# A transformer block on eight cores: the opening's stacks and factors made in parts, and half of the second group's stacks placed behind the second chunk's maxima

## The chip, the cores and the metric

One Trainium2 chip, eight cores, one program on all of them. The batch of 16 sequences is split over the cores, two sequences to each; every core holds all the weights, and no core talks to another. The metric is the device time in microseconds of the slowest core.

## The reference

x is (16, 1024, 256) in float32. One block of attention and one feed-forward block, each between layer norms and with a residual:

```python
x = x + layernorm(attention(layernorm(x)))     # 16 heads of 16, causal softmax, W_qkv, W_out with biases
x = x + layernorm(ffn(layernorm(x)))           # relu(x W1q^T + b1) W2q^T + b2

def quantize(W):                               # W1q, W2q
    gamma = mean(abs(W))
    return clip(round(W / (gamma + 1e-5)), -1, 1)
```

## The kernel before

Everything on a core is written by hand for five instruction streams: TensorE (PE), VectorE (DVE), ScalarE (ACT), GpSimd (POOL) and SyncE (SP, which issues nearly all DMAs). The order is a list of items; each engine walks through the same list and executes the items that are its own, in that order, and waits on semaphores for the others. Four segments follow one another: "opening" prepares the first sequence, "first" does its attention while the second sequence is prepared, "last" does the second sequence's attention beside the first's feed-forward, "closing" ends the second's. The opening's list is written out (OPENING, L333); the other three are laid out by PLAN (L110), which gives each item a slot. A slot is one score product "st" with its exponential; a (group, chunk) unit has 16 slots for chunk 0 and 32 for chunk 1.

**Attention.** Sixteen heads are taken in four groups of four, and 1024 queries in two chunks of 512. Products need more than bfloat16 gives, so q and k are split into three bfloat16 terms HI, MID and LO, made from one product "qk": ScalarE rounds it to HI, VectorE forms the rest, ScalarE rounds that to MID, and "ql" subtracts to give LO. PAIRS lists the six products of terms that are kept. They become one matmul of depth 96: the tile qst holds the six query terms of 16 rows each above one another, kst the six key terms, for a slot g % 2. Filling them takes 12 DMAs of 64 KB per group and chunk (six for q, six for k); these are the "stacks", issued by stack_part (L850). A thirteenth small one sets three rows of qst to zero. Rows 96 to 127 of both tiles hold constant factors, made by GpSimd ("factors") and copied over the tiles by VectorE ("spread", L1199 on); with them the causal mask and the row maxima come out of the same product.

**Maxima.** Softmax needs each row's maximum before the exponentials. Items ("s", g, u) multiply a block of scores on TensorE (L1458) into a bank of ring_d, and VectorE reduces it to pm (L1223). Eleven units belong to chunk 0, 27 to chunk 1. When a chunk's units are done, "split" turns the maxima into three bfloat16 terms, TensorE transposes them, VectorE copies them to nmT (L1250, item "nm"), and SyncE sends nmT into three rows of qst (stack_max, L932). Only then can TensorE make the scores "st" of that chunk (L1421), which ScalarE turns into probs (L1130), GpSimd masks, and TensorE multiplies with v into acc (L1437, "pv").

**SyncE's order.** In the opening: x, the weights, seven and ten of the first group's stacks for the two chunks (GpSimd issues the other five and two), the first chunk's stack_max, then the second group's stacks for chunk 0. In the first segment, for each group g: with g = 0 the next sequence's x is loaded first (load_x); then stack(g + 1, chunk 1), stack_max(g, chunk 1), stack_max(g + 1, chunk 0), and stack(g + 2, chunk 0). The variable "before" tells how many of the thirteen stacks of chunk 1 go ahead of stack_max(g, chunk 1): six with g = 1, all thirteen with the other groups.

**Warm products.** Items "warm" are matmuls of the identity into a bank that nobody reads (L1400); WARM gives their numbers.

**The feed-forward weights.** W1 and W2 are loaded in the opening; ScalarE sums their absolute values ("gsum"), TensorE and VectorE make gamma, and GpSimd quantises in pieces from slot 21 of the first segment on ("quant"). v is made by four products of two tiles each; VectorE adds the bias into vst, and GpSimd copies the groups into v ("vcopy").

## Time and profile before

| | us |
|---|---|
| median of 3 runs (lowest, highest) | 421.68 (421.57, 422.31) |
| the profiled execution | 422.92 |
| its span, on the slowest core | 421.4 (all cores: 418.3 to 421.4) |
| busy: PE, DVE, ACT | 380.1 (90%), 326.4 (77%), 267.0 (63%) |
| busy: POOL | 180.0 (43%) |

The span runs from the first to the last instruction of the slowest core. A busy share is an average over stages with different limits, so the rows further down are taken from stretches. The rows of a timeline tell when an instruction began, how long it took, and in brackets how long its engine had stood idle before it and who released it. A chain of work is followed back from the last instruction, at each step to what released it.

### The profile page before, as it was taken

Reading aid. Unit: us, or ns where it says so; the run is one execution under the profiler, and the core shown is the slowest. Engines: PE = TensorE matmul, PEld = TensorE weight load, DVE = VectorE, ACT = ScalarE, POOL = GpSimd, SP = SyncE. Lnnn points to the kernel's source line nnn. Section 1 sums busy time; section 2 is a strip of 40 time slices with the busy share of each in tenths; the row PEclk is TensorE's granted clock in tenths of the full one; section 3 lists DMA queues with packets and bytes.
Section 4 is the critical chain, followed back from the end, with each engine's and each line's share of the span. In section 5 each row is a group of like instructions: output and inputs, shape, how many; then the busy total and the mean of one; then the engine's idle time right before and its main releaser. Section 6 shows DMA issues by size and latency. Waiting matters only on the chain.

```text
span 421.4 us, 10914 instructions; the slowest of 8 cores (418.3 to 421.4 us)
## 1 busy us (share of the span) xinstructions
PE 380.1 (90%) x2943; PEld 234.7 (56%) x2943; DVE 326.4 (77%) x705; ACT 267.0 (63%) x586; POOL 180.0 (43%) x274
## 2 busy tenths in 40 slices
PE   5687888998999999899999899999999998788991
PEld 5675634443356565544574356666567652287891
DVE  2868897899999868798878899888688856466663
ACT  0554056766976786676758786755566748648761
POOL 4791215286885624402214743114362435424342
PEclk9697999999999999999999999999999999998997
DMA  6844162022012002202310211023101000100011
GB/s 175 216 108 92 59 157 44 0 78 79 30 62 70 1 14 78 67 2 90 108 62 0 77 41 40 3 79 121 61 2 51 2 3 2 52 2 0 3 51 50
DMA packets 27826, 23.49 MB, mean 56 GB/s; under 512 B 6474, under 2 KB 27402, under 8 KB 27770
## 3 DMA queue, kind: packets, MB, share of 16 engines
q1 hardware_dynamic: 27418, 22.34, 18.1%
q0 software_dynamic: 352, 0.46, 0.6%
q8 instruction: 28, 0.46, 0.5%
q14 instruction: 28, 0.23, 0.2%
HBM read 7.74 MB, written 2.10 MB: 23 GB/s over the span
## 4 chain that ended last, share of the span: by engine, by line
PE 58%; DVE 10%; SPq 10%; issue 7%; POOL 6%; DMA 4%; ACT 4%; ACTq 0%; DVEq 0%; POOLq 0%
PE acc L1437 13%; PE ring_d L1458 11%; PE ring_a L1421 11%; SPq L862 8%; PE ring_a L1552 5%; PE facc L1567 4%; PE ring_d L1381 3%; PE ring_d L1514 3%; DVE stats L1345 2%; POOL rstd L1071 2%; PE facc L1458 2%; DVE pm L1223 2%; ACT probs L1130 2%; DMA qst<-nmT 2%; PE ring_d L1498 2%
## 5 line engine op out<-in xcount | busy, mean ns | idle before, releaser
L1130 ACT ACTIVATE probs<-ring_a 128x512 f32<-128x512 f32 (+3 forms) x384 | 167.7, 494 | 82.4 <-PE ring_a L1421 81.5
L1223 DVE TENSOR_REDUCE pm<-ring_d 128x1 f32<-128x512 f32 (+3 forms) x256 | 158.0, 654 | 20.2 <-PE ring_d L1458 19.0
L1421 PE MATMUL ring_a<-qst,kst 99*128 99x512 bf16 (+3 forms) x384 | 118.2, 327 | 7.0 <-ACT probs L1130 3.6
L1458 PE MATMUL ring_d<-kst,qst 96*128 96x512 bf16 (+4 forms) x484 | 92.7, 277 | 6.8 <-DVE rest L1283 2.1
L1057 POOL TENSOR_SCALAR_AFFINE_SELECT probs<-probs 128x512 f32<-128x512 f32 x64 | 42.5, 666 | 88.1 <-ACT probs L1130 84.8
L1437 PE MATMUL acc<-probs,v 128*17 128x512 f32 (+3 forms) x768 | 77.5, 490 | 0.1
L1458 PEld LDWEIGHTS ring_d<-kst,qst 96*128 96x128 bf16 (+1 forms) x484 | 37.2, 97 | 50.7 <-issue 39.0
L1421 PEld LDWEIGHTS ring_a<-qst,kst 99*128 99x128 bf16 x384 | 35.5, 97 | 47.1 <-issue 35.5
L1567 PE MATMUL facc<-w2T,h_hi 128*128 128x256 f32 x128 | 31.0, 324 | 3.5 <-DVE h_lo L752 3.0
L1223 DVE TENSOR_REDUCE pm<-facc 128x1 f32<-128x512 f32 (+3 forms) x48 | 31.4, 653 | 3.3 <-PE facc L1458 3.0
L730 ACT ACTIVATE r<-ring_a,b_col 128x256 f32<-128x256 f32 x54 | 22.6, 468 | 16.9 <-PE ring_a L1552 16.7
L1068 POOL TENSOR_SCALAR var<-mv 128x2 f32<-128x2 f32 (+1 forms) x20 | 6.7, 333 | 61.7 <-DVE mv L1352 61.6
L752 DVE TENSOR_TENSOR h_lo<-r,h_hi 128x512 fp32r<-128x512 f32 x32 | 24.5, 764 | 5.9 <-ACT h_hi L744 5.7
L1437 PEld LDWEIGHTS acc<-probs,v 128*17 128x17 f32 x768 | 14.5, 96 | 21.7 <-issue 17.0
L1567 PE MATMUL facc<-w2T,h_lo 128*128 128x256 f32 x128 | 25.8, 283 | 0.0
L1567 PEld LDWEIGHTS facc<-w2T,h_hi 128*128 128x128 f32 x128 | 21.2, 194 | 8.3 <-issue 6.9
L1345 DVE BATCH_NORM_STATS2 stats<-y 128x6 f32<-128x256 f32 x48 | 17.9, 416 | 4.6 <-POOL y L765 3.0
L1458 PE MATMUL facc<-kst,qst 96*128 96x128 bf16 (+4 forms) x92 | 18.3, 277 | 3.1 <-DMA qst<-qc 2.0
L1400 PE MATMUL ring_a<-ident_bf 128*128 128x128 bf16 x205 | 18.8, 261 | 2.3 <-POOL ident_bf L992 2.3
L1071 POOL TENSOR_TENSOR rstd<-var,half_neg 128x2 f32<-128x2 f32 (+1 forms) x22 | 20.6, 938 | 0.0
L1567 PEld LDWEIGHTS facc<-w2T,h_lo 128*128 128x128 f32 x128 | 20.1, 193 | 0.0
L742 POOL CAST h_hi<-r 128x512 fp32r<-128x512 f32 x16 | 10.6, 665 | 20.9 <-ACT r L730 13.7
(176 smaller groups left out, 605.4 us busy)
## 6 DMA issues: line engine op xcount, KB each, us to landing
qst<-qc SPq DMA_DIRECT2D x93, 64.0 KB, 3.0
kst<-kc SPq DMA_DIRECT2D x92, 64.0 KB, 2.9
xin<-x SPq DMA_DIRECT2D x4, 512.0 KB, 6.2
xin<-x SPq DMA_DIRECT2D x2, 1024.0 KB, 6.2
out<-y SPq DMA_DIRECT2D x3, 512.0 KB, 3.0
y<-L_ffn_W SPq DMA_DIRECT2D x1, 1024.0 KB, 8.6
vst<-L_attn_W_qkv SPq DMA_DIRECT2D x6, 128.0 KB, 5.2
hat_y<-L_ffn_W SPq DMA_DIRECT2D x1, 512.0 KB, 10.5
```

The lines of the kernel that those rows point to most:

```text
L730: op = nc.scalar.activation(dst, src, ACT.Relu, bias=bias)
L752: ops.tensor_tensor(h_lo[:, u % HB, :, :], r[:, u % RB, :, :], h_hi[:, u % HB, :, :].bitcast(F32), ALU.subtract).then_inc(h_lo_done, 1)
L862: eng.dma_start(dst, src[heads, term, cols]).then_inc(done, 16)
L1057: nc.gpsimd.affine_select(out=diag, in_=diag, compare_op=ALU.is_ge, fill=0.0, base=0, pattern=[[0, GROUP], [1, P]], channel_multiplier=-1) ...
L1071: nc.gpsimd.tensor_tensor(rstd[:, e, 0:t], var[:, e, 0:t], half_neg[:, 0:t], ALU.pow).then_inc(ln_sems["rstd"][k], 1)
L1130: nc.scalar.activation(probs[seg.buffer(g, s) % PT][:, j, columns(s, off)], bank[:, off:BANK], ACT.Exp, scale=SCALE).then_inc(a_taken, 1)
L1223: nc.vector.tensor_reduce(pm[:, k0 // BANK, i, js[0]:js[-1] + 1], bank[:, 0:w * len(js)].rearrange("p (j w) -> p j w", w=w), AX_X, ALU.max ...
L1345: op = nc.vector.bn_stats(stats[:, e, i, :], src[:, t0 + i, :])
L1421: nc.tensor.matmul(bank[:, off:BANK], kst[g % 2][0:ROWS, j, P * kt:P * (kt + 1)], qst[g % 2][0:ROWS, c, j, off:BANK], start=True, stop=Tru ...
L1437: mm = nc.tensor.matmul(acc[QUAD * j:QUAD * j + HD + 1, off:BANK], v[:, kt, GROUP * (g % NG) + j, 0:HD + 1], probs[seg.buffer(g, s) % PT][ ...
L1458: mm = nc.tensor.matmul(bank[:, n * w + x0:n * w + x1], qst[g % 2][0:rows, i // CT, j, P * (i % CT):P * (i % CT + 1)], kst[g % 2][0:rows, ...
L1567: mm = nc.tensor.matmul(facc[:, D * t:D * (t + 1)], h[:, u % HB, i, P * t:P * (t + 1)], w2T[:, f, :], start=(f == 0 and n == 0 and t == 0) ...
```

## The change

- **Stacks in parts.** The first group's stacks are no longer issued when all three terms are done. Each waits for its own term (first_stacks): eight per chunk on SyncE, with HI first and LO last, and four per chunk, the MID terms, on GpSimd.
- **Factors in parts.** Instead of one copy over all four tiles, VectorE copies only the first group's tiles, chunk by chunk; ScalarE copies the second group's, chunk 0 in the opening and chunk 1 in the first segment. Their readers wait for the part.
- **Loads.** W_qkv's v part is loaded ahead of the k and q part of the second half; W1 stands behind the first chunk's stacks on SyncE, W2 and both feed-forward biases behind the first chunk's stack_max. Each has a semaphore of its own.
- **The opening's order.** The second chunk's layer norm moves behind the first chunk's q and k. The second chunk's products run between the first chunk's maxima. Only six of the 27 maxima units of chunk 1 remain in the opening; 21 go to slots 0 to 13 of the first segment. The paired warm products between those units go, and the warm numbers change. ScalarE runs one Exp on a constant at its start.
- **v and gamma.** ScalarE copies the opening's four v products (VectorE added the bias before); GpSimd adds the bias when it fills v, group 0 in the opening, the others at slots 16, 30 and 50. gsum and gamma move to slots 2 to 16.
- **SyncE later.** "before" is now six of thirteen everywhere except for the first segment's group 2, and load_x stands behind the remaining stacks.

```diff
-HW_STACKS = 7
-HW_STACKS_1 = 10
+SYNC_STACKS = (((2, 0), (4, 0), (5, 0), (0, 1), (3, 1), (4, 1), (0, 0), (2, 1)),) * 2
+POOL_STACKS = (((3, 0), (1, 0), (5, 1), (1, 1)),) * 2
...
+WHOLE_STACKS = (("first", 2),)
...
-WARM = (75, 30, 40, 36, 2)
+WARM = (112, 8, 96, 12, 24, 16)
...
-        ("scores", 0, 1): (-4, 9, 8, 13),
+        ("scores", 0, 1): (0, 13, 13, 14),
...
-        ("qk", 1): (10, 13, 26, 28),
+        ("qk", 1): (13, 14, 26, 28),
...
-        ("vcopy", -1): (-20,),
+        ("spread", 1, 1): (6, 9),
+        ("gsum", 0): (2,),
+        ("gsum", 1): (12,),
+        ("gsum", 2): (14,),
+        ("gsum", 3): (15,),
+        ("gamma",): (16,),
+        ("vcopy", -3): (16,),
+        ("vcopy", -2): (30,),
+        ("vcopy", -1): (50,),
...
-    ("X", "norm1", 0), ("factors",), ("X", "norm", 0), ("X", "bn", 1), ("X", "mom", 1), ("X", "rstd", 1),
-    ("xT", 0, 0), ("lo", "xT", 0, 0), ("wsplit", 2), ("xT", 0, 1), ("wsplit", 1), ("stack", 0), ("X", "norm1", 1),
-    ("X", "norm", 1), ("lo", "xT", 0, 1), ("spread",), ("warm", 1), ("qk", 0, 0, 0), ("lo", "qk", 0, 0, 0), ("wosplit",),
-    ("stack", 1), ("qk", 0, 0, 1), ("lo", "qk", 0, 0, 1), ("ql", 0, 0, 0), ("ql", 0, 0, 1),
-    ("xT", 1, 0), ("lo", "xT", 1, 0), ("xT", 1, 1), ("lo", "xT", 1, 1), ("warm", 2), ("qk", 0, 1, 0),
-    ("lo", "qk", 0, 1, 0), ("qk", 0, 1, 1), ("lo", "qk", 0, 1, 1), ("ql", 0, 1, 0), ("ql", 0, 1, 1), ("v", 0), ("v", 1), ("v", 2), ("s", 0),
-    ("s", 1), ("s", 2), ("s", 3), ("s", 4), ("s", 5), ("s", 6), ("s", 7), ("s", 8), ("s", 9), ("s", 10),
-    ("warm", 3), ("split", 4, 0), ("nm", 4, 0), ("gsum", 0), ("gsum", 1), ("s0", 0), ("s0", 1), ("s0", 2), ("gsum", 2),
-    ("s0", 3), ("v", 3), ("s0", 4), ("vcopy", 0), ("warm", 4), ("s0", 5), ("warm", 4), ("s0", 6), ("warm", 4), ("s0", 7),
-    ("vcopy", 1), ("warm", 4), ("s0", 8), ("gamma",), ("warm", 4), ("s0", 9), ("vcopy", 2), ("warm", 4), ("s0", 10),
-    ("warm", 4), ("s0", 11), ("warm", 4), ("s0", 12), ("warm", 4), ("s0", 13), ("warm", 4), ("s0", 14), ("warm", 4),
-    ("s0", 15), ("warm", 4), ("s0", 16),
+    ("X", "norm1", 0), ("factors",), ("X", "norm", 0),
+    ("xT", 0, 0), ("lo", "xT", 0, 0), ("xT", 0, 1), ("lo", "xT", 0, 1), ("warm", 1), ("X", "bn", 1), ("X", "mom", 1),
+    ("X", "rstd", 1), ("spread", 0, 0, 1), ("qk", 0, 0, 0), ("lo", "qk", 0, 0, 0), ("qk", 0, 0, 1), ("spread", 0, 0, 0),
+    ("lo", "qk", 0, 0, 1), ("ql", 0, 0, 0), ("ql", 0, 0, 1), ("stack", 0), ("X", "norm1", 1), ("X", "norm", 1), ("wsplit", 2),
+    ("warm", 2), ("xT", 1, 0), ("lo", "xT", 1, 0), ("xT", 1, 1), ("lo", "xT", 1, 1), ("spread", 0, 1, 1), ("spread", 0, 1, 0),
+    ("wsplit", 1), ("warm", 3), ("qk", 0, 1, 0), ("s", 0), ("s", 1), ("qk", 0, 1, 1), ("lo", "qk", 0, 1, 0), ("s", 2),
+    ("lo", "qk", 0, 1, 1), ("s", 3), ("ql", 0, 1, 0), ("s", 4), ("ql", 0, 1, 1), ("stack", 1), ("warm", 5), ("v", 0), ("spread", 1, 0, 1), ("s", 5),
+    ("s", 6), ("s", 7), ("s", 8), ("v", 1), ("spread", 1, 0, 0), ("wosplit",), ("s", 9), ("s", 10), ("warm", 4), ("split", 4, 0),
+    ("nm", 4, 0), ("s0", 0), ("s0", 1), ("v", 2), ("s0", 2), ("s0", 3), ("s0", 4), ("v", 3), ("vcopy", 0), ("s0", 5),
...
-                eng.wait_ge(factors_spread, 4)
+                eng.wait_ge(factors_spread[slot], 2 * (c + 1))
                 eng.dma_start(qst[slot][ROW_MAX:ROWS, c, :, :], zeros).then_inc(done, 16)
                 return
             n, w = divmod(n, 2)
@@ -861,6 +876,32 @@
             dst, src = ((qst[slot][rows, c, :, :], qc), (kst[slot][rows, :, cols], kc))[w]
             eng.dma_start(dst, src[heads, term, cols]).then_inc(done, 16)
+        def first_stacks(eng, seg, c, stacks, done):
+            waited = set()
+            for n, w in stacks:
+                term = PAIRS[n][w]
+                if (term, w) not in waited:
+                    if term == HI:
+                        eng.wait_ge(hi_done, seg.done("hi", "qk", 0, c, w))
+                    elif term == MID:
+                        eng.wait_ge(qm_done, seg.done("ql", "ql", 0, c, w))
+                    else:
+                        eng.wait_ge(ql_done, seg.done("ql", "ql", 0, c, w))
+                    eng.nop(nofuse=True)
+                    waited.add((term, w))
+                stack_part(eng, 0, c, 2 * n + w, done)
+        def spread(slot, c, w):
+            src = (query_factors, key_factors)[w]
+            if w == 0:
+                dst = qst[slot][ROW_MAX:P, c, :, :].rearrange("p j (n f) -> p (j n) f", f=P)
+                return [(dst, src.unsqueeze(1).to_broadcast([P - ROW_MAX, dst.shape[1], P]))]
+            dst = kst[slot][ROW_MAX:P, :, BANK * c:BANK * (c + 1)].rearrange("p j (n f) -> p j n f", f=P)
+            src = src.unsqueeze(1).unsqueeze(1).to_broadcast([P - ROW_MAX, GROUP, CT, P])
+            return [(dst, src)]
...
-                    if not has_c:
-                        load_x(seg, range(CH))
                     for g in range(NG):
                         if g < NG - 1 or has_a:
-                            before = STACKS // 2 if g == 1 else STACKS
+                            before = STACKS if (seg.name, g) in WHOLE_STACKS else STACKS // 2
                             stack(seg, g + 1, 1, 0, before)
                         stack_max(seg, g, 1)
                         if g < NG - 1 or has_a:
                             stack(seg, g + 1, 1, before, STACKS)
                             if g == 0 and has_c:
                                 load_residual(seg.ib - 1)
+                            if g == 0 and not has_c:
+                                load_x(seg, range(CH))
                             stack_max(seg, g + 1, 0)
...
-                    load_weights()
-                    stack(seg, NG, 0, 0, HW_STACKS)
-                    stack(seg, NG, 1, 0, HW_STACKS_1)
+                    load_qkv(2, v_loaded)
+                    load_qkv(1, qkv_loaded)
+                    load_bias(sp, 1, qkv_loaded)
+                    sp.dma_start(raw_o, w_out.rearrange("(k p) f -> p k f", p=P)).then_inc(o_loaded, 16)
+                    sp.dma_start(bo_row[:, :], b_out.partition_broadcast(P)).then_inc(o_loaded, 16)
+                    sp.dma_start(bv_row[:, :], b_qkv[2 * D:3 * D].partition_broadcast(P)).then_inc(o_loaded, 16)
+                    first_stacks(sp, seg, 0, SYNC_STACKS[0], first_stacked[0])
+                    sp.wait_ge(pool_stacked[0], 16 * len(POOL_STACKS[0]))
+                    sp.dma_start(y[:, :, :], w1.rearrange("(t p) d -> p t d", p=P)).then_inc(ffn_loaded[0], 16)
+                    first_stacks(sp, seg, 1, SYNC_STACKS[1], first_stacked[1])
                     stack_max(seg, NG, 0)
+                    sp.dma_start(raw_w2[0], w2[0:P, :]).then_inc(ffn_loaded[1], 16)
+                    sp.dma_start(b1_col[:, :], b1.rearrange("(c p) -> p c", p=P), allow_slow_non_contiguous=True).then_inc(ffn_loaded[1], 16)
+                    sp.dma_start(raw_w2[1], w2[P:2 * P, :]).then_inc(ffn_loaded[2], 16)
+                    sp.dma_start(b2_row[:, :], b2.partition_broadcast(P)).then_inc(ffn_loaded[2], 16)
                     stack(seg, NG + 1, 0, 0, STACKS)
...
-                        if g >= 0:
+                        if seg.name == "opening":
+                            pool.wait_ge(v_taken, TT // 2)
+                        elif g >= 0:
                             pool.wait_ge(d_taken, seg.done("d_take", "v", TT // 2 - 1))
                         need(pool, pv_step, (seg.ib * NG + g + 1) * NS)
                         pool.nop(nofuse=True)
                         h = GROUP * (g % NG)
-                        nc.gpsimd.tensor_copy(v[:, :, h:h + GROUP, 0:HD],
-                                              vst[:, :, HD * h:HD * (h + GROUP)].rearrange("p t (j d) -> p t j d", d=HD)).then_inc(v_copied, 1)
+                        dst, src = v[:, :, h:h + GROUP, 0:HD], vst[:, :, HD * h:HD * (h + GROUP)].rearrange("p t (j d) -> p t j d", d=HD)
+                        if seg.name == "opening" or (seg.name == "first" and g < 0):
+                            bias = bv_row[:, HD * h:HD * (h + GROUP)].rearrange("p (j d) -> p j d", d=HD).unsqueeze(1).to_broadcast([P, TT, GROUP, HD])
+                            op = nc.gpsimd.tensor_tensor(dst, src, bias, ALU.add)
+                        else:
+                            op = nc.gpsimd.tensor_copy(dst, src)
+                        op.then_inc(v_copied, 1)
...
+            act.wait_ge(const_pool, 4)
+            nc.scalar.activation(gpart[:, 0:1], neg_round[:, 0:1], ACT.Exp)
             def work(seg):
                 for item in seg.items:
                     kind, *key = item
-                    if kind == "gsum":
+                    if kind == "spread" and key[0] == 1:
+                        act.wait_ge(factors_made, N_FACTORS)
+                        for dst, src in spread(*key):
+                            op = nc.scalar.activation(dst, src, ACT.Copy)
+                        op.then_inc(factors_spread[1], 1)
+                    elif kind == "v" and seg.name == "opening":
+                        u, = key
+                        if u == 0:
+                            for part in range(3):
+                                act.wait_ge(wqkv_split[part], WQKV_SPLIT[part])
+                        elif u == TT // 2 - 1:
+                            act.wait_ge(wo_split, 2)
+                        act.wait_ge(d_full, seg.done("d", *item))
+                        nc.scalar.activation(vst[:, 2 * u:2 * u + 2, :], ring_d[seg.place("d", item, DR[seg.name])][:, :].rearrange("p (t d) -> p t d", t=2),
+                                             ACT.Copy).then_inc(v_taken, 1)
```

## Rows read from the trace of the kernel before

**Rows 1.** The chain of work that ended last, opening: start us, us, what

```profile
25.27 1.00 DVE kc L838
...
30.23 5.52 DMA qst<-qc
...
56.56 0.59 SPq L862
...
64.65 0.76 SPq L854
...
65.50 2.28 DMA qst<-nmT
...
67.92 0.38 PE ring_a L1421
```

**Rows 2.** Busy time by stretch: stretch, length, engines' busy time (instructions), granted clock, DMA

```profile
70.00:80.00 10.00, 9.86 (x69) 5.17 (x72) 8.07 (x18) 7.25 (x14) 3.04 (x3) 1.00 0.00 0
```

**Rows 3.** Timeline of VectorE: start, us, operation, count, [idle before it <- releaser]

```profile
17.22 2.36 DVE L1206 COPY kst<-factors 32x4096 bf16<-32x4096 bf16 x2
...
36.49 0.69 DVE L1223 TENSOR_REDUCE pm<-facc 128x4 f32<-128x512 f32 x1 [1.29 <-PE facc L1458]
...
42.73 0.17 DVE L1234 CAST nm<-pm 128x16 bf16<-128x16 f32 x1
...
44.61 0.22 DVE L1250 COPY nmT<-ring_d 48x128 bf16<-48x128 bf16 x1 [1.05 <-PE ring_d L1466]
...
62.01 0.19 DVE L1236 TENSOR_TENSOR nm<-pm 128x16 bf16<-128x16 f32 x1
...
63.88 0.22 DVE L1250 COPY nmT<-ring_d 48x128 bf16<-48x128 bf16 x1
```

**Rows 4.** Lines of VectorE, 44.9 to 62.1 us: busy us, mean ns | idle

```profile
L1223 DVE TENSOR_REDUCE pm<-ring_d 128x1 f32<-128x512 f32 (+3 forms) x20 | 12.3, 662 | 0.0
...
L1223 DVE TENSOR_REDUCE pm<-facc 128x1 f32<-128x512 f32 (+2 forms) x7 | 4.6, 664 | 0.1
```

**Rows 5.** Lines of VectorE by shape, 0 to 26 us

```profile
L1206 DVE COPY qst<-oT 32x4096 bf16<-32x4096 bf16 x2 | 2.8, 1424 | 0.0
...
L1274 DVE TENSOR_TENSOR xT_lo<-ring_d,xT_hi 128x512 fp32r<-128x512 f32 x2 | 1.4, 692 | 0.3 <-ACT xT_hi L1144 0.2
...
L1283 DVE SCALAR_TENSOR_TENSOR rest<-ring_d,bqk_col,qc 128x512 f32<-128x512 f32 x1 | 0.8, 751 | 0.6 <-ACT qc L1154 0.6
```

**Rows 6.** Timeline of ScalarE, opening

```profile
10.25 1.28 ACT L826 ACT_TABLE_LOAD   x1 [10.25 <-POOL shift L1074]
...
11.55 2.07 ACT L826 ACTIVATE hat_x<-xin,shift,rstd 128x256 f32<-128x256 f32 x4
...
31.98 1.90 ACT L1106 ACTIVATE att<-y 128x2048 f32<-128x2048 f32 x1
```

**Rows 7.** Timeline of TensorE

```profile
2.31 6.16 PE L1400 MATMUL ring_a<-ident_bf 128*128 128x128 bf16 x75 [2.31 <-POOL ident_bf L992]
...
73.35 0.38 PE L1458 MATMUL ring_d<-kst,qst 96*128 96x512 bf16 x1
...
177.17 0.38 PE L1421 MATMUL ring_a<-qst,kst 99*128 99x512 bf16 x1 [1.03 <-DMA qst<-nmT]
```

**Rows 8.** Busy time by stretch of 2 us, TensorE idle since 8.47

```profile
12.00:14.00 2.00, 0.24 (x1) 0.27 (x2) 1.90 (x8) 1.62 (x4) 1.24 (x5) 0.74 0.84 203
```

**Rows 9.** Timeline of GpSimd

```profile
8.78 1.05 POOL L1071 TENSOR_TENSOR rstd<-var,half_neg 128x4 f32<-128x4 f32 x1
...
16.64 1.85 POOL L1071 TENSOR_TENSOR rstd<-var,half_neg 128x4 f32<-128x4 f32 x1
...
48.52 2.29 POOL L1085 COPY v<-vst 128x512 f32<-128x512 f32 x4 [13.53 <-DVE vst L1300]
```

**Rows 10.** Timeline of SyncE's DMA issues

```profile
14.81 7.04 SPq L894 DMA_DIRECT2D b_row<-L_ffn_b  x1
```

**Rows 11.** The page's DMA issues: KB each, median us to landing

```profile
kst<-kc SPq DMA_DIRECT2D x92, 64.0 KB, 2.9
```

75 lines of the change are left out of this document (33 added, 42 removed).

## The prediction

> **What bounds the kernel now.** I read the chain of work first, then the stretches, then each engine's own order in the opening. The chain does not run through one engine there: it goes from VectorE's last low part of the first chunk (ends 26.27) into SyncE's stack issues and their transfers (landing 35.75), later through a long row of SyncE issues and the transfer of the second chunk's maxima (landing 67.78), and only from 67.92 through TensorE [rows 1]. From there TensorE is the bound: 9.86 of 10 us busy in 70 to 80 [rows 2]. So what counts is when TensorE can make its first scores against the second chunk (67.92, "the start" below); whatever moves that moment moves the end by as much, as the work behind it keeps its order.
>
> Two things hold the start back. First, VectorE: the maxima of the first group's second chunk run without a gap from 44.93 to 62.01, 27 of them with 16.9 us of (overlapping) busy time and 0.1 idle [rows 3, 4], and they begin only when the first chunk's are finished (nmT ends 44.83). Second, SyncE: nmT for the second chunk ends at 64.10 [rows 3], but SyncE issues its transfer at 65.50, behind thirteen stacks that began at 56.56 (twelve pitches to 64.65: 0.67 each) [rows 1].
>
> **The change part by part.** I follow the VectorE order, since it has to do the same work before the start, and note where another engine could be late instead.
>
> *Opening up to the low parts.* Until 17.22 VectorE does the same work in another order (weight split, both statistics, two low parts of xT). Then before it spread the factors over all four tiles: two key copies from 17.22 (2.36 together) and two query copies (2.8), some 5 us [rows 3, 5]. After, only halves for the first chunk stand there: 2 of at most 0.71 (half of 1424 ns) [rows 5]. With two rests of 0.75 [rows 5] and two low parts of 1.00 (the nearer of the two, the key one [rows 1]): 17.2 + 1.4 + 1.5 + 2.0 = 22.1, against 26.27. For this q and k must be there in time. ScalarE's table load of 1.28, which stood between the shift and the first normalisation [rows 6], goes to the start where the engine idles; the thirty warm products ahead of q and k become eight; the second chunk's normalisation (2.07 for four [rows 6]) stands behind the q and k copies now. That puts q and k some 5 us earlier (an estimate), enough cover at the full clock. If that cover is gone the low parts wait for TensorE: see the clock, below.
>
> *First stacks.* They were issued when everything was done, twelve almost at once, and landed up to 5.5 us later [rows 1]. Now each part leaves when its term is ready, eight from SyncE and four from GpSimd, so only the last one counts: 22.1, an issue of 0.67, 2.9 to land [rows 1, 11]: 25 to 26. The weights' loads that stood ahead of them now come later.
>
> *First chunk's maxima.* ScalarE reaches the second normalisation after the last rest (20.1): one more rounding, 2.07 of normalising, transposes and a copy; I put these at 4.0, an estimate from the 2.07, so VectorE goes on at 24.1. From there: two low parts of xT 2 x 0.69 and two half spreads 2 x 0.71 [rows 5], eleven maxima 6.24 (36.49 to 42.73) and 2.10 from the split to the end of nmT (42.73 to 44.83) [rows 3], two rests 1.5, two low parts 2.0. Sum 14.6, so nmT ends at 38.7 instead of 44.83: 6.1 earlier. The stacks are there by 26, when the first of those maxima could begin (24.1 + 2.8 = 26.9): hidden, with about 1 us to spare.
>
> *Second chunk's maxima.* The v copies go to ScalarE and the gamma step behind the maxima: 17.08 (44.93 to 62.01) loses about 0.6 for v and 0.45 for gsum and gamma, so 16.0. The chain ends at 38.8 + 16.0 = 54.8 instead of 62.01: 7.2 earlier. Only six of the 27 stand ahead of the first exponentials now, the rest among them; that changes when ScalarE works, not how long VectorE needs. TensorE's paired warm products between the units go; their cover is not needed as long as the clock stays up.
>
> *The start.* From the split to the start it was 5.91 (62.01 to 67.92); 1.40 of it was nmT waiting for SyncE (64.10 to 65.50) [rows 1, 3]. With six stacks ahead and seven behind, SyncE is there in time: from the first chunk's transfer at 38.8, four loads (about 3.3, an estimate), 13 and 6 stacks at 0.67 (12.7), it is free at 55.7, and nmT ends at 54.8 + 2.1 = 56.9. So the start comes at 54.8 + 4.5 = 59.3: **8.6 earlier**.
>
> *What the moves cost.* Queued behind the second chunk's transfer are now seven stacks and the next batch's load. The stacks are wanted by the first unit of the second group's second chunk, 5.4 after the start (73.35 against 67.92) [rows 1, 7], at 64.7; they are issued from 57.8, end by 62.5 and land by 65.4 at the latest, or 64.8 for the small last one if it lands in 2.3 as the maxima's transfer does [rows 1]. So this costs nothing to 0.7; I take 0.3. The load is needed some tens of us later: nothing. The sums of |W| (1.90 for the largest [rows 6]) and two of the spreads come into ScalarE's share beside the first chunk's exponentials: between 41 and 54.8 it has about 14 us for roughly 13 us of work by these rows, so 0 to 1; I take 0. A spread on ScalarE has no row; it lies between 0.3 (nothing but the fixed part) and the 1.90 of 128x2048 [rows 6], and I took 1.90. GpSimd makes the first batch's v with a sum instead of a copy: three in the first segment, from 0.57 (2.29 for four [rows 9]) up to about 2.1; masks could wait for them, 0 to 1 in all; I take 0.2.
>
> *Halves elsewhere.* In the first segment's last group TensorE idled 1.03 for a queued transfer at 177.17 [rows 7]. Splitting removes this wait, but the next unit in its order needs the whole set of those stacks, which now land 0.8 later: I book 0.3 won. The other split places showed no wait of that size: 0, within 0.4 either way.
>
> Sum: 8.6 - 0.3 - 0.2 + 0.3 = 8.4. The profiled execution took 422.92 (span 421.4, 1.5 around it), 1.24 above the median of 421.68; the gain is the same for both: 414.5 by the profiled one, **413.3** by the median.
>
> **Weighed against the skill.** VectorE's half of 4096 takes 0.71 and ScalarE's nearest row 1.90 [rows 5, 6]. The Trainium skill (ScalarE: Activation LUTs, Rules for kernel authors) says that simple elementwise work belongs on VectorE, up to about three times faster there in bf16. By that rule four spreads would lose 4.8 of engine time; were all of it on the path, the result would be 418.1. The stretch shows ScalarE with little to do there, so I keep the sum.
>
> **The rivals.** *TensorE's clock.* TensorE stood still from 8.47, and the granted clock averaged 0.74 in 12 to 14 [rows 8]: from 2.4 to 1.2 GHz half way through. Now 112 warm products end near 10.7 (75 took 6.16 [rows 7]) and the transposes come at 12.4, so I expect it to stay up. If it falls, two products of q and k take about twice 1.4 and VectorE waits some 2: 415.3. *SyncE as the bound.* A stall of an issue, or the seven late stacks, makes the wait reappear 5.4 after the start; a price of 1 to 3: 415.3. *GpSimd's stacks starve.* Its power of 128x4 took 1.05 alone and 1.85 beside VectorE's copies [rows 9]; four stacks now leave from GpSimd beside the low parts (2.0 of VectorE). Held for all of that they land at 27 to 28, about 1 late: 414.3. The Trainium skill (SBUF — State Buffer, SBUF: two separate sides) has such a rule: transfers issued by GpSimd wait for their descriptors while VectorE holds the shared port. The rows agree for arithmetic; none shows it for a transfer. *Gain not carried.* Behind the start VectorE or GpSimd, not TensorE, sets the pace and half is given back: 417.5. *Slower.* SyncE was held for 7.04 on one issue behind the weights' loads [rows 10]. Such loads now stand ahead of the second chunk's stacks and ahead of the second group's. Held 7.04 at both, with 1.4 and 1.2 of slack, it costs 5.6 + 5.8 = 11.4, more than the 8.4: 424.7. It decides from 8.4 of stalls beyond slack; against it speaks that each place has at most 1 MB queued.
>
> **How the numbers follow.** Forecast 0.64; clock 0.12; SyncE 0.10; GpSimd 0.05; not carried 0.05; slower 0.04. The forecast's own bounds: down by 2.5 (ScalarE reaching the second chunk sooner than my 4.0, the whole 1.03 won, landing hidden), up by 1.5. The first three rivals end at 417: range 410.8 to 417. Beyond 0.2% (0.84 us, about what a measurement of this kernel tells apart): faster 0.95, same 0.01, slower 0.04.
>
> **What would show it.** In the changed profile: first nmT ending near 38.7, second near 56.9 with its transfer issued at once, first scores against the second chunk near 59.3 after an idle of at most 1; TensorE nearly full from there. Wrong if the second nmT is early and the start is not, if the granted clock is at half around 15 or 45, or if SyncE has a gap of several us inside its stacks.

## The result: slower, though the opening became shorter

The changed kernel takes 426.22 us (median of four runs), the kernel before 422.00 beside it: ratio **1.0092**, 95% interval 1.0063 to 1.012. That is slower, where 413.3 was predicted with a range of 410.8 to 417. Its profiled execution took 427.96 us, 1.86 above its span. Some executions are some per cent slower on one die; the ratios here and below leave them out, the medians in us do not.

First the spans by core (span, mean granted clock). Before, the cores lay between 418.3 and 421.4; now one is lower still and one far higher:

```profile
core 3: 417.8 us, clock 0.991
core 4: 426.1 us, clock 0.968
```

VectorE's timeline of the slowest core (4), against [rows 3]:

```profile
17.29 0.69 DVE L1269 COPY kst<-factors 32x2048 bf16<-32x2048 bf16 x1
...
21.09 0.69 DVE L853 TENSOR_TENSOR kc<-rest,kc 128x512 bf16<-128x512 f32 x1 [0.23 <-ACT kc L1227]
24.53 1.29 DVE L1338 TENSOR_TENSOR xT_lo<-ring_d,xT_hi 128x512 fp32r<-128x512 f32 x2 [2.74 <-ACT xT_hi L1210]
...
39.50 0.22 DVE L1314 COPY nmT<-ring_d 48x128 bf16<-48x128 bf16 x1 [0.54 <-PE ring_d L1529]
40.10 0.69 DVE L1287 TENSOR_REDUCE pm<-ring_d 128x1 f32<-128x512 f32 x1 [0.38 <-PE ring_d L1521]
...
42.06 1.29 DVE L1287 TENSOR_REDUCE pm<-ring_d 128x1 f32<-128x512 f32 x2 [0.68 <-PE ring_d L1521]
...
44.66 1.29 DVE L1287 TENSOR_REDUCE pm<-ring_d 128x1 f32<-128x512 f32 x2 [0.71 <-PE ring_d L1521]
...
56.83 1.89 DVE L1287 TENSOR_REDUCE pm<-ring_d 128x1 f32<-128x512 f32 x3 [1.25 <-PE ring_d L1521]
58.82 0.19 DVE L1300 TENSOR_TENSOR nm<-pm 128x16 bf16<-128x16 f32 x1
...
60.37 0.22 DVE L1314 COPY nmT<-ring_d 48x128 bf16<-48x128 bf16 x1 [0.61 <-PE ring_d L1529]
```

The spread is half, the low parts end at 21.78, the first nmT at 39.72 (44.83 before), the second at 60.59 (64.10). SyncE sends it at once, against 65.50 in [rows 1]:

```profile
60.67 0.74 SPq L960 DMA_DIRECT2D qst<-nmT  x1
61.46 0.58 SPq L877 DMA_DIRECT2D qst<-qc  x1
```

So the start is at 63.08 in place of 67.92, and as a median over the eight cores at 61.5 in place of 66.8. The opening does what it was meant to do, by less than forecast. The same core's clock fell once ahead of the start, which bears on that (a stretch's length, busy time of TensorE, weight loads, VectorE, ScalarE, GpSimd, then the granted clock):

```profile
48.00:51.00 3.00, 2.41 (x12) 0.91 (x12) 3.00 (x6) 2.98 (x7) 0.64 (x1) 0.91 1.14 171
51.00:54.00 3.00, 3.00 (x12) 1.21 (x10) 3.00 (x7) 2.95 (x5) 0.64 (x1) 0.50 1.16 127
54.00:57.00 3.00, 3.00 (x16) 0.70 (x14) 1.75 (x4) 2.04 (x3) 0.64 (x1) 0.50 0.91 119
```

Then TensorE of the same core:

```profile
63.08 0.38 PE L1483 MATMUL ring_a<-qst,kst 99*128 99x512 bf16 x1
63.29 0.40 PE L1521 MATMUL ring_d<-kst,qst 96*128 96x128 bf16 x4
66.27 0.35 PE L1466 MATMUL ring_d<-gsum,aT_lo 128*128 128x2 f32 x2 [2.59 <-DVE gsum L1275]
66.49 0.38 PE L1483 MATMUL ring_a<-qst,kst 99*128 99x512 bf16 x1
...
68.90 0.63 PE L1483 MATMUL ring_a<-qst,kst 99*128 99x512 bf16 x1
```

TensorE stands for 2.59 us ahead of gamma's two products; all eight cores show 2.53 to 2.60 there. A little later the same product takes 0.63 for 0.38. The stretches show why:

```profile
63.00:66.00 3.00, 0.69 (x9) 0.45 (x6) 2.90 (x5) 1.81 (x5) 1.68 (x2) 1.00 0.30 99
66.00:69.00 3.00, 2.73 (x17) 1.82 (x18) 2.89 (x8) 2.04 (x5) 2.12 (x3) 0.76 0.38 84
69.00:72.00 3.00, 3.00 (x26) 1.25 (x24) 2.17 (x4) 2.33 (x5) 2.60 (x3) 0.67 0.81 283
```

Behind the stop the clock falls from 2.4 to 1.2 GHz for a while. VectorE, which TensorE waits for, is full (2.90 of 3), and its timeline tells with what:

```profile
64.30 0.74 DVE L1347 SCALAR_TENSOR_TENSOR rest<-ring_d,bqk_col,kc 128x512 f32<-128x512 f32 x1
64.96 0.14 DVE L1274 COPY gsum<-gpart 128x1 f32<-128x1 f32 x1
65.02 1.11 DVE L1275 TENSOR_TENSOR gsum<-gpart 128x1 f32<-128x1 f32 x1
66.05 0.68 DVE L1287 TENSOR_REDUCE pm<-ring_d 128x2 f32<-128x512 f32 x1
```

GpSimd at the same time:

```profile
64.96 1.15 POOL L853 TENSOR_TENSOR qc<-rest,qc 128x512 bf16<-128x512 f32 x1 [0.35 <-ACT qc L1227]
```

A sum of one element per partition takes 1.11 us beside GpSimd's 1.15. Two more stops of TensorE on this core, both for stacks:

```profile
96.48 0.62 PE L1521 MATMUL ring_d<-kst,qst 128*128 128x128 bf16 x8 [1.54 <-DMA qst<-factors]
...
250.47 0.38 PE L1521 MATMUL ring_d<-kst,qst 128*128 128x128 bf16 x4 [1.71 <-DMA qst<-factors]
```

The first waits for the third group's stacks, which SyncE issues behind the maxima of the second group; the other stands where the moved qk of the last segment comes in.

Two tables of mine, from many rows. The first gives the start of the nmT copies, median of eight cores (1st, 2nd, 3rd, 4th, 5th, 11th, 12th, 16th):

```
before              43.7  63.2  83.5  98.1 107.6 215.0 250.9 343.0
changed             39.4  58.8  82.9  97.7 107.7 214.3 251.6 343.4
a_again (changed)   39.8  60.0  83.0  98.0 108.5 215.2 252.6 344.6
e2_qk_back          39.1  58.9  82.2  97.1 107.0 213.5 249.4 341.3
e3_both             39.4  59.1  82.0  97.0 107.2 213.9 249.8 341.4
e5_warm_gamma       39.4  58.9  82.6  97.3 106.6 212.9 250.7 342.4
e7_gsum_late        40.0  59.7  80.3  95.9 105.6 212.4 248.4 340.0
e11_before_halves   44.2  63.6  83.4  98.0 107.3 214.1 250.0 342.0
```

A lead of 4.4 at the second nmT is 0.6 at the third: 24.1 us lie between them, 20.3 before. And 37.3 lie between the 11th and the 12th, 35.9 before. From the second to the fifth the mean of the eight cores (the mean core, below) is 44.3 before and 48.8 changed.

The second gives what the lowered clock took: the length of a stretch times (1 - granted clock), mean per core, and in brackets how many cores show a fall:

```
                    12 to 45   45 to 62   62 to 80   80 to 120  240 to 262
before              3.83 (8)   0.42 (1)   0.00 (0)   0.00 (0)   0.00 (0)
changed             0.00 (0)   0.64 (2)   2.14 (8)   0.21 (1)   1.07 (5)
a_again             0.43 (2)   1.71 (5)   1.92 (7)   0.42 (2)   1.07 (5)
e1_gamma_later      0.00 (0)   0.43 (2)   1.06 (4)   0.43 (2)   0.85 (4)
e2_qk_back          0.00 (0)   1.28 (4)   1.28 (6)   0.00 (0)   0.00 (0)
e3_both             0.64 (2)   0.64 (2)   1.07 (5)   0.21 (1)   0.00 (0)
e4_before_qk        3.38 (8)   0.00 (0)   0.00 (0)   0.00 (0)   1.06 (5)
e5_warm_gamma       0.21 (1)   0.21 (1)   0.00 (0)   0.00 (0)   0.85 (4)
e6_whole            0.21 (1)   1.07 (3)   0.64 (2)   0.63 (3)   0.85 (4)
e7_gsum_late        0.64 (3)   0.43 (1)   0.00 (0)   0.21 (1)   0.00 (0)
e8_slots            0.00 (0)   0.85 (2)   0.00 (0)   1.92 (7)   0.00 (0)
e9_nops             0.64 (3)   0.43 (1)   1.06 (5)   0.21 (1)   0.00 (0)
e10_best            0.00 (0)   1.28 (4)   0.64 (3)   1.92 (8)   0.00 (0)
e11_before_halves   4.01 (8)   0.21 (1)   0.00 (0)   0.00 (0)   0.00 (0)
```

Which cores fall differs from run to run; the time is that of the slowest, so a core that falls at several places sets it.

### The profile page after: what moved, and what is told of

It reads as the page before. It is cut to its first block, busy times and chain, and to the rows that moved or that the text cites. A ratio compares the mean times of both kernels' runs of the same rounds, so it can differ in the third digit from the quotient of the medians.

```text
span 426.1 us, 11072 instructions; the slowest of 8 cores (417.8 to 426.1 us)
## 1 busy us (share of the span) xinstructions
PE 383.6 (90%) x3006; PEld 236.6 (56%) x3006; DVE 323.1 (76%) x701; ACT 278.1 (65%) x595; POOL 180.7 (42%) x275
## 3 DMA queue, kind: packets, MB, share of 16 engines
q1 hardware_dynamic: 27338, 22.28, 18.7%
## 4 chain that ended last, share of the span: by engine, by line
PE 56%; SPq 11%; DVE 11%; issue 7%; POOL 5%; DMA 5%; ACT 4%; DVEq 0%; ACTq 0%; POOLq 0%
PE acc L1499 11%; PE ring_d L1521 11%; SPq L877 10%; PE ring_a L1483 10%; PE ring_a L1615 6%; PE facc L1630 5%; PE ring_d L1443 4%; DMA qst<-factors 3%; DVE pm L1287 2%; PE ring_d L1577 2%; DVE stats L1405 2%; DMA bqk_col<-L_attn_b_qkv 2%; PE facc L1521 2%; PE ring_d L1561 2%; POOL rstd L1108 2%
## 5 line engine op out<-in xcount | busy, mean ns | idle before, releaser
L1196 ACT ACTIVATE probs<-ring_a 128x512 f32<-128x512 f32 (+3 forms) x384 | 168.6, 494 | 66.3 <-PE ring_a L1483 64.8
L1483 PE MATMUL ring_a<-qst,kst 99*128 99x512 bf16 (+3 forms) x384 | 121.9, 334 | 4.6 <-ACT probs L1196 3.5
L1521 PE MATMUL ring_d<-kst,qst 96*128 96x512 bf16 (+4 forms) x482 | 94.5, 281 | 11.8 <-DMA qst<-factors 6.2
L1499 PE MATMUL acc<-probs,v 128*17 128x512 f32 (+3 forms) x768 | 78.7, 497 | 0.1
L1483 PEld LDWEIGHTS ring_a<-qst,kst 99*128 99x128 bf16 x384 | 36.4, 99 | 44.7 <-issue 33.2
L743 ACT ACTIVATE r<-ring_a,b_col 128x256 f32<-128x256 f32 x54 | 22.6, 468 | 18.2 <-PE ring_a L1615 17.9
L1499 PEld LDWEIGHTS acc<-probs,v 128*17 128x17 f32 x768 | 14.6, 96 | 22.9 <-issue 18.6
L1462 PE MATMUL ring_a<-ident_bf 128*128 128x128 bf16 x268 | 17.7, 231 | 2.3 <-POOL ident_bf L1031 2.3
```

Of the source, the lines that this page charges most:

```text
L1196: nc.scalar.activation(probs[seg.buffer(g, s) % PT][:, j, columns(s, off)], bank[:, off:BANK], ACT.Exp, scale=SCALE).then_inc(a_taken, 1)
L1483: nc.tensor.matmul(bank[:, off:BANK], kst[g % 2][0:ROWS, j, P * kt:P * (kt + 1)], qst[g % 2][0:ROWS, c, j, off:BANK], start=True, stop=Tru ...
L1499: mm = nc.tensor.matmul(acc[QUAD * j:QUAD * j + HD + 1, off:BANK], v[:, kt, GROUP * (g % NG) + j, 0:HD + 1], probs[seg.buffer(g, s) % PT][ ...
L1521: mm = nc.tensor.matmul(bank[:, n * w + x0:n * w + x1], qst[g % 2][0:rows, i // CT, j, P * (i % CT):P * (i % CT + 1)], kst[g % 2][0:rows, ...
```

## The experiments

Theory A: the opening's lead is lost at two places that the prediction booked at nothing, the gamma step and the moved qk of the last segment, and each stop of TensorE there is followed by a lower clock. Theory B: the lead cannot be carried at all, or the split stacks lose it. Every ratio is to the kernel before on the same chip.

**Gamma later** (e1_gamma_later).

```diff
-        ("gamma",): (16,),
+        ("gamma",): (24,),
-        ("quant", 0): (21, 33, 39, 49, 58, 63, 65, 71),
+        ("quant", 0): (25, 33, 39, 49, 58, 63, 65, 71),
```

> The changed kernel with the gamma step eight slots later in the first segment (24 in place of 16; the first quantisation piece, which needs gamma, follows from 21 to 25). Theory A (the opening's gain is lost at the gamma step: TensorE waits 2.6 us for the sum on VectorE at 63.7 to 66.3 and the granted clock falls behind it): no such wait, clock near 1 between 63 and 72 in most cores, first unit of the second group's second chunk near 69 to 70 in place of 72.5, time 3 to 5 us below the changed kernel (421 to 423). Theory B (the gain could not be carried, because the stacks or another engine are late behind the start anyway): the wait goes, another one of 2 to 4 us stands before 84, and the time stays within 1 us of 426.2.

Measured: 425.00 us, ratio 1.0043 (1.0002 to 1.0085). The wait for the sum is gone, but in its place stand 1.24 to 1.30 for a rest of VectorE (the step that subtracts HI from q or k) and 0.58 for its maxima, and four cores still fall. The gain is smaller than expected: half of the 2.59 was VectorE's queue, not gamma. The interval overlaps that of the changed kernel, so the time alone does not show a gain; from the second to the fifth nmT the mean core takes 47.4 for 48.8.

**The qk slots put back** (e2_qk_back).

```diff
-        ("qk", 1): (27, 33, 36, 37),
+        ("qk", 1): (27, 30, 34, 37),
```

> The changed kernel with the four slots of the last segment's first qk projection put back to those of the kernel before (27, 30, 34, 37). Theory A (the moved slots delay the query stacks of the third group, so that TensorE waits 1.4 to 1.7 us near 245 to 250 and some cores' clock falls to half for 3 us behind it): the wait shrinks below 0.5, the stretch between the nmT copies at 215 and 251 is 35.9 in all cores again in place of 37.7 in five of them, time 1 to 3 us below the changed kernel (423 to 425). Theory B (those stacks are late because half of the stacks now stand behind the maxima, whatever the qk slots are): wait and clock stay, time within 0.5 us of 426.2.

Measured: 424.24 us, ratio 1.0028 (1.0003 to 1.0052). The 11th and the 12th nmT are 35.9 apart in the median again, and no core falls between 240 and 262. Theory A.

**Both** (e3_both).

> Both of the two edits before: gamma eight slots later in the first segment, qk of the last segment put back. Theory A: the two gains add, 4 to 8 us below the changed kernel, 418 to 422, so at or below the kernel before; the lead of the second nmT (4 to 5 us against the kernel before) is still there at the end less 1 to 2 us for the wait at the second group's stacks. Theory B (the work behind the start is bound by something else): less than 2 us below the changed kernel, 424 or more.

Measured: 423.30 us, ratio 1.0002 (0.9976 to 1.0028). The kernel is level with the one before. Against 1.0092 that is 0.0090 won, somewhat less than theory A's 4 us and than the two gains apart (0.0049 and 0.0064). And 22.9 us still lie between the second and the third nmT, against 20.3 before, so something there is left.

**The stacks whole again** (e6_whole).

```diff
-WHOLE_STACKS = (("first", 2),)
+WHOLE_STACKS = (("first", 0), ("first", 2), ("first", 3), ("last", 0), ("last", 2), ("last", 3))
```

> The changed kernel with the splitting of the stacks undone: all stacks of the next group's second chunk stand ahead of the second chunk's maxima again, except in the second group, as in the kernel before. The opening, the gamma step, the moved load and the qk slots stay as changed. Theory A (the splitting is not what costs): the second nmT comes 1.5 to 5 us later in the first segment since SyncE reaches its transfer later, and the time is 0 to 2 us above the changed kernel. Theory B (the seven late stacks are what loses the gain): first unit of the second group's second chunk earlier than 72.5, waits on its stacks gone, time 2 to 5 us below the changed kernel.

Measured: 424.92 us, ratio 1.0062 (1.0031 to 1.0093), so below the changed kernel, where A had it level or above, but by less than the 2 us that B wanted. TensorE now stops ahead of gamma, for the maxima's transfer (core 0):

```profile
63.87 0.38 PE L1483 MATMUL ring_a<-qst,kst 99*128 99x512 bf16 x1 [2.05 <-DMA qst<-nmT]
```

One wait takes the other's place (0.48 to 2.09 on the eight cores), and gamma then waits for 1.00 at most. This run alone does not clear the halves; e11_before_halves below has them without the rest of the change, and there no cost shows.

**The changed kernel again** (a_again), beside the next three.

> The changed kernel itself, on the same chip as the three runs beside it, as their measure. Theory A and B alike: 1.006 to 1.012 times the kernel before; a wait of about 2.6 us of TensorE for the gamma sum in every core and a granted clock of about 0.5 to 0.7 in one of the stretches 63 to 72.

Measured: 428.79 us, ratio 1.0106 (1.0056 to 1.0156); the wait is 2.53 to 2.60 in every core, and seven fall.

**TensorE kept busy while it waits for gamma** (e5_warm_gamma).

```diff
+                        for _ in range(44):
+                            nc.tensor.matmul(bank[:, 0:P], ident_bf[:, :], ident_bf[:, :], start=True, stop=True)
                         pe.wait_ge(gamma_step, 4)
```

> The changed kernel with 44 small products of the identity written into the bank of the gamma step ahead of its wait, so that TensorE works on while it waits for the sum on VectorE. It parts the stall from the clock. Theory A (the stall is followed by a fall of the granted clock, and that costs as much again): the clock stays near 1 between 63 and 72, the second group's first nmT comes 1 to 2 us earlier than in the changed kernel, time 1 to 2 us below it. Theory C (only the order of VectorE and TensorE counts and the clock is a by-product): clock up, the time within 0.5 us of the changed kernel.

Measured: 424.88 us, ratio 1.0029 (0.9997 to 1.0061). Core 5:

```profile
63.77 2.62 PE L1466 MATMUL ring_d<-ident_bf 128*128 128x128 bf16 x44 [1.51 <-DVE rest L1347]
66.23 0.34 PE L1468 MATMUL ring_d<-gsum,aT_lo 128*128 128x2 f32 x2
```

Gamma's products come no earlier than before (65.9 to 67.5 on the eight cores, 65.0 to 67.1 in a_again), yet no core falls between 62 and 120, and the kernel is some 0.8% nearer to the kernel before than the unchanged one beside it (of three runs). So the clock is a cost of its own, though of less than the 0.8%: from the second to the last nmT the mean core takes 282.8 for 285.1 in a_again and 284.5 in the changed kernel, so 1.7 to 2.3 us; the second nmT of a_again also came 0.9 later, with five cores fallen between 45 and 62. But 23.7 us lie between the second and the third nmT, as in the changed kernel (24.1 and 23.0): there the lower clock was covered by VectorE, and what was won shows only behind 98. Where exactly, these rows do not settle.

**The sum later too** (e7_gsum_late). On top of both edits, VectorE's sum goes behind the second group's maxima:

```diff
-        ("gsum", 3): (15,),
-        ("gamma",): (24,),
+        ("gsum", 3): (24,),
+        ("gamma",): (30,),
-        ("quant", 0): (25, 33, 39, 49, 58, 63, 65, 71),
+        ("quant", 0): (32, 35, 39, 49, 58, 63, 65, 71),
```

> The kernel with gamma eight slots later and the qk slots put back, and beyond that VectorE's sum for gamma from slot 15 to 24, gamma from 24 to 30, the first two quantisation pieces at 32 and 35. Theory A (behind the start VectorE is full, and the 1.25 us of the sum, 1.11 of it beside a GpSimd instruction, and 0.24 of gamma stand ahead of the maxima that TensorE's banks wait for): the first nmT of the second group comes 1.2 to 2 us earlier (from 22.9 to about 21.3 us behind the second nmT), and with the chain of stacks behind it the time falls by 1 to 2 us against that kernel, below the kernel before (ratio 0.995 to 0.999). Theory B (the stacks or the clock set the pace there): less than 0.4 us.

Measured: 421.71 us, ratio **0.9954** (0.9922 to 0.9986): faster than both kernels. VectorE of core 0:

```profile
68.40 0.68 DVE L1287 TENSOR_REDUCE pm<-ring_d 128x1 f32<-128x512 f32 x1
69.00 0.14 DVE L1274 COPY gsum<-gpart 128x1 f32<-128x1 f32 x1
69.06 0.15 DVE L1275 TENSOR_TENSOR gsum<-gpart 128x1 f32<-128x1 f32 x1
```

What is left of TensorE's wait there:

```profile
63.71 0.33 PE L1521 MATMUL ring_d<-kst,qst 96*128 96x256 bf16 x2 [1.27 <-DVE rest L1347]
```

The same sum takes 0.15 without GpSimd beside it. 20.6 us lie between the second and the third nmT, and no core falls between 62 and 80: theory A. The wait that is left, 1.18 to 1.30 on the eight cores, is for a rest of the first segment's projection, whose slots the change moved too (13 and 14 for 10 and 13); no run puts these back, so whether they cost anything is open.

**The kernel before with the qk slots alone** (e4_before_qk).

```diff
-        ("qk", 1): (27, 30, 34, 37),
+        ("qk", 1): (27, 33, 36, 37),
```

> The kernel before with nothing but the last segment's four qk slots as in the change (27, 33, 36, 37 for 27, 30, 34, 37). Theory A (that edit alone delays the stacks of the third group and drops the clock of some cores): 1.4 to 3 us slower than the kernel before, a wait of 1 us or more for the stacks' transfer near 245 to 251. Theory B (it costs only together with the split stacks): within 0.4 us.

Measured: 425.81 us, ratio 1.0065 (1.0038 to 1.0092), so 2.7 us. On core 0 SyncE's first stack of that group leaves at 236.46, in the kernel before at 232.99, with the nmT transfer ahead of it at 214.78 and 215.35. TensorE waits, and the clock falls behind it (one product takes 0.33, the same a little later 0.53):

```profile
247.50 0.38 PE L1458 MATMUL ring_d<-kst,qst 128*128 128x128 bf16 x4 [2.53 <-DMA qst<-factors]
247.72 0.33 PE L1421 MATMUL ring_a<-qst,kst 99*128 99x384 bf16 x1
...
248.52 0.53 PE L1421 MATMUL ring_a<-qst,kst 99*128 99x384 bf16 x1
```

Theory A, without any of the rest of the change.

**The kernel before with the halves and the moved load alone** (e11_before_halves).

```diff
-                    if not has_c:
-                        load_x(seg, range(CH))
-                            before = STACKS // 2 if g == 1 else STACKS
+                            before = STACKS if (seg.name, g) == ("first", 2) else STACKS // 2
+                            if g == 0 and not has_c:
+                                load_x(seg, range(CH))
                             stack_max(seg, g + 1, 0)
```

> The kernel before with the other half of the change alone: six of the stacks ahead of the second chunk's maxima and seven behind them in all groups but one, and the next batch's load behind the maxima; the opening, the gamma step and the qk slots are the old ones. Theory A (the halves take away SyncE's wait ahead of the second nmT's transfer, 1.4 us in the profile of before, and TensorE's 0.8 to 1.0 near 177, and cost up to 0.3 at the late stacks): 0.5 to 2 us faster than the kernel before. Theory B (the late stacks take back what is won): within 0.5 us.

Measured: 422.16 us, ratio 0.9981 (0.9951 to 1.001): 0.8 us faster in the middle of its interval, which reaches no change. SyncE's wait ahead of the second maxima is gone on every core (0.29 from copy to issue, for 0.29 to 1.62), which brings the start from 66.8 to 66.3 in the median. In the last segment the 15th nmT copy follows the 14th after 9.8 us in place of 11.8, and the 16th follows the 15th after 43.1 in place of 41.2: nearly all given back.

**Later starts for three sets of scores** (e8_slots), on top of the later sum, so that TensorE does other units while stacks land:

```diff
-        ("scores", 2, 0): (57, 64, 67, 73),
+        ("scores", 2, 0): (59, 65, 67, 73),
-        ("scores", 3, 0): (101, 112, 113, 117),
+        ("scores", 3, 0): (102, 112, 113, 117),
-        ("scores", 4, 1): (160, 188, 192),
+        ("scores", 4, 1): (162, 188, 192),
```

> The kernel with the later sum, and three starts of units moved back: the scores of the third group's first chunk from slot 57 to 59 (end 64 to 65), of the fourth group's first chunk from 101 to 102, of the next batch's second chunk from 160 to 162, so that TensorE does other units while the stacks land. Theory A (the waits of 0.9 to 1.2 us near 92, up to 1.2 near 104 and 0.7 to 1.1 near 174 for stacks that SyncE issues behind a maxima transfer are on the path): these waits shrink to 0.3 or less, time 0.8 to 2 us below the kernel with the later sum. Theory B (another wait takes their place, since VectorE and the exponentials follow the same units): within 0.5 us.

Measured: 421.97 us, ratio 0.9974 (0.995 to 0.9997): no gain on 0.9954. The waits for stacks near 92 and 174 are gone, and others stand in their place (core 0):

```profile
93.22 0.27 PE L1483 MATMUL ring_a<-qst,kst 99*128 99x256 bf16 x1 [0.71 <-ACT probs L1196]
94.67 1.05 PE L1499 MATMUL acc<-probs,v 128*17 128x512 f32 x8 [1.19 <-POOL probs L1094]
```

Seven cores fall between 80 and 120. Theory B.

**Four empty instructions on VectorE** (e9_nops), on top of the later sum. The closing is about 1 us longer in every kernel with the new opening: from the last nmT to the end 77.4 or more in the median core, against 76.4 in the three with the old one. Core 5 of the kernel with both edits shows where:

```profile
396.06 0.25 DVE L1412 BATCH_NORM_AGGREGATE mv<-stats 128x2 f32<-128x6 f32 x2 [0.51 <-DVE stats L1405]
...
398.15 0.64 POOL L1111 TENSOR_TENSOR shift<-negmean,rstd 128x2 f32<-128x2 f32 x1
```

Before it is 0.15 and 0.19 on this core. The closing's work is the same, but VectorE's program is four instructions shorter.

```diff
                         nc.vector.memset(rden[:, :, :], 0.0).then_inc(out_stored, 1)
+                        for _ in range(4):
+                            dve.nop(nofuse=True)
```

> The kernel with the later sum, and four empty instructions at the start of VectorE's program. In every changed kernel, and in none of the two with the old opening, the closing shows one gap of 0.51 us in place of 0.15 between the statistics and their sum on VectorE, then a GpSimd shift of 0.66 in place of 0.20 and a wait of TensorE of 0.96 near 400; the instructions of the closing are the same, but VectorE's program is four instructions shorter. Theory P (the gap hangs on where an instruction stands in VectorE's program): with four empty ones the gap is 0.15 again, the shift 0.20, the wait of 0.96 gone, the stretch from the last nmT copy to the end about 76.4 in place of 77.4, time 0.7 to 1.0 us below the kernel with the later sum. Theory Q (it hangs on what the other engines do at that time): gap and time as they were.

Measured: 423.55 us, ratio 1.0005 (0.9979 to 1.003). Again core 5:

```profile
396.85 0.75 DVE L1407 BATCH_NORM_STATS2 stats<-y 128x6 f32<-128x256 f32 x2 [0.46 <-DVE y L1376]
397.76 0.25 DVE L1414 BATCH_NORM_AGGREGATE mv<-stats 128x2 f32<-128x6 f32 x2 [0.15 <-DVE stats L1407]
```

The pause did not go, it moved to an earlier step of the same chain, so shift and wait stayed. Theory P is half right: the pause moved when the program grew by four empty instructions. Its cause stays open. The kernel is 0.5% slower than the one without them (1.0005 for 0.9954, on another chip), and that is not from the closing: TensorE's wait at 63 to 67 is 1.60 to 1.67 us in all cores, where it was 1.18 to 1.30, and five of them fall behind it, for none.

**Both of the last two** (e10_best):

> Both: the three later starts and the four empty instructions on VectorE. If both theories A and P hold, 1.5 to 3 us below the kernel with the later sum, ratio 0.988 to 0.992 to the kernel before, which would be about the 8.4 us less 4 that the opening lost; if neither, the ratio of the later sum, 0.995.

Measured: 423.70 us, ratio 1.0014 (0.9989 to 1.0039). Neither half paid alone, and together they cost; the kernel with the later sum stays the best. This run differs from e8_slots, on the same chip, by the four empty instructions alone, so it is their cleaner price: 1.0014 for 0.9974, some 0.4%. The wait at 63 to 67 is 1.60 to 1.66 again, for 1.24 to 1.29, and three cores fall behind it, for none.

## Why the prediction was wrong

**The opening held as a mechanism; its size was too large.** The low parts ended at 21.78 (predicted 22.1), VectorE went on at 24.53 (24.1), the second nmT's transfer left at once, and the table load stands at 1.56, out of the way. The first nmT ended at 39.72 for 38.7, and then the term that I sized at 16.0 fails, the second chunk's maxima: from 40.10 to 58.82 they took 18.7. Two parts of that have different grounds. VectorE idled 0.68 and 0.71 for TensorE, whose v products and first scores now stand among those units; all eight cores show these two within 0.1, and six of them took 17.3 to 17.4 in all. The third idle, 1.25, ends a stretch of half clock (51 to 57 in the rows of the result). Two cores fell there and took 18.2 and 18.7; over the eleven kernels with the new opening 27 cores fell between 45 and 62 and took 17.4 to 18.7, and the 61 that did not took 17.3 to 17.4 (with the old opening 2 of 24 fell there). So "their cover is not needed as long as the clock stays up", said of the paired warm products that went, failed on its condition, on two cores here and on five in a_again; that their absence is what let the clock fall is not shown, as no run puts them back. The start came 4.8 earlier on this core, 5.3 in the median, not 8.6. The core that I read (the slowest of the profile) was also one of the late ones: its 67.92 stands against a median of 66.8.

**Behind the start, the step that failed first is "the gamma step behind the maxima", booked as a gain of VectorE and at nothing where it went.** It came to stand where VectorE has no room: it works through a queue of maxima and rests from 63 to 72, and TensorE's banks wait for that. The sum on VectorE (0.14 and 1.11) and TensorE's products behind it made a wait of 2.53 to 2.60 in all cores. Moving gamma alone took away part of it, moving the sum too most of the rest: with the qk slots back the mean core takes 48.0 from the second to the fifth nmT, with gamma later 47.6, with the sum later too 45.7 (44.3 before). The ratio goes from 1.0028 to 0.9954, about 3.1 us, by runs on two chips.

**The second is an edit that had no term: the last segment's qk slots.** They were in the diff, but neither in my list of the change nor in the sum. Each of them is the start of a projection whose stacks SyncE issues next; the group's first stack left 3.5 us later, and that edit alone costs the kernel before 2.7 us.

**The third is "as the work behind it keeps its order", with which the lead was carried to the end.** The rival "gain not carried" had the right place (VectorE sets the pace behind the start) at a chance of 0.05, with half given back; in the changed kernel all of it was, and more. Even with both faults mended, of 3.5 us of lead at the second nmT (59.7 for 63.2) the mean core keeps 1.6 at the end (418.0 for 419.6 over the runs that the ratio counts): 1.0 goes between the third nmT and the fourth, where TensorE waits 0.8 to 1.5 for stacks near 92, and about 1 in the closing. The start of that kernel is 4.4 earlier in the median, not 8.6; that and these two make up most of what its 1.9 us of gain lack to the forecast's 8.4. That the waits near 92 cause the 1.0 is argued, not shown: e8_slots moved them and won nothing.

**The clock** was a rival, but at the wrong place. It stayed up where the forecast wanted it first: between 12 and 45 the kernel before loses 3.8 us per core by the second table and the changed one nothing (0.4 in a_again). It fell on some cores between 45 and 62, as said, and on nearly all behind the new stops.

**What did not come.** SyncE held no issue for 7 us. My sum for SyncE adds up to 54.8, not 55.7 (38.8 + 3.3 + 12.7); by either it is in time, and it was: its last stack ahead of the second nmT ended at 55.45. GpSimd's stacks did not starve: its first four issues took 1.12 and 1.02 us by pairs beside VectorE's subtractions, for 0.51 each in the kernel before, and TensorE's first scores at 26.55 waited for no transfer. The rule of the Trainium skill cited for that (SBUF — State Buffer, SBUF: two separate sides) cost nothing here for transfers. For arithmetic the same section of the Trainium skill says that of a VectorE instruction with two inputs in SBUF and a GpSimd instruction that reads SBUF the one that starts first keeps the shared port for its whole length. The rows of the gamma sum agree: GpSimd starts at 64.96 and ends at 66.11, the sum starts at 65.02 and ends at 66.13. ScalarE's spreads took 1.91 each for VectorE's 0.69 to 1.00, as the rule of the Trainium skill weighed ahead (ScalarE: Activation LUTs, Rules for kernel authors) has it, and VectorE's maxima did not wait beside them except where the clock had fallen.

**The halves.** That "the next unit in its order needs the whole set of those stacks" came true: between 175 and 181 the eight cores wait 0.58 to 1.20 for the split stacks, where 0.60 to 1.46 had been waited for the maxima's transfer (1.03 in [rows 7]). The 0.3 booked as won was not to be seen.

## What to carry to other kernels

A work item that is taken off one engine's critical stretch has to be priced where it lands: look up whether that stretch of that engine has idle time, and count every engine that waits in order behind it. Every line of a table of slots is an edit; cost each, down to the transfers that it starts, before a lead is carried to the end. Where TensorE is the bound, a new stop can cost more than its length: look at the granted clock behind it in all cores, and let the empty places of a neighbouring engine, not its order in the source, decide where a small step goes.

## What the runs showed of the hardware that I had not expected

- Stops of TensorE of 2.50 to 2.60 us were followed by 1.2 GHz on eight, seven and six of eight cores (changed, a_again, e2_qk_back), stops of 1.60 to 1.67 on five and three (e9_nops, e10_best), and stops of 1.18 to 1.30 on none, in the two runs that have no other wait near. The length alone does not decide: in e6_whole two cores with stops of 1.94 and 2.09 did not fall, and core 4 of the changed kernel fell between 48 and 51 with no wait above 0.27 in the 10 us before, TensorE being busy 2.72 and 2.41 of 3 in the last two stretches. Which cores fall changes from run to run, and so the slowest core spreads.
- A sum of one element per partition on VectorE took 1.11 us beside a GpSimd instruction of 1.15, and 0.15 without one; GpSimd's shift of two elements took 0.64 beside a VectorE subtraction and 0.19 without one.
- Four empty instructions moved a pause of about 0.36 us on VectorE from one instruction to another and cost some 0.4% of the time (e10_best against e8_slots); a wait of TensorE is 0.4 us longer with them in both kernels that have them. Why is open.
